# A graph-attention kernel: rows weighted in place, a plain one-hot as moving operand

### Which function is being tuned?

```python
h = relu(layernorm(x))
x_proj = (concat([h[src], efeats], 1) @ W_proj_w.T + W_proj_b).reshape(-1, H, D)
e = sum(x_proj * attn_vec, -1)
emax = segment_max(e, dst)
ex = exp(e - emax[dst])
denom = segment_sum(ex, dst)
m = (x_proj * (ex / denom[dst])[:, :, None]).reshape(-1, H * D)
h_neigh = segment_sum(m, dst)
o = relu((h_neigh + h) @ W_out_w.T + W_out_b)
out = x + layernorm(o) * ln_gamma + ln_beta
```

### What does the change do?

The rows of a window are multiplied by ex in place, once per window, behind the reading of the logits. The one-hot (now f32) goes to TensorE as it is: 20 moving columns for each tile instead of 80, and the four heads land on their own 32 partitions of one block. The denominators come from four more small products per window, with ex_sb (a second copy of ex, in SBUF, 4 columns for each tile) as the stationary operand; they land on partitions 0 to 3. One addition per window then covers both. The factor that rescales the carried node is needed for the four denominators too, so one small product (decay_turn) and one Exp on ScalarE bring it to partitions 0 to 3. The buffers sx and sx_sum and their waits are gone.

```diff
@@ -120,9 +120,8 @@
         dst_rel = sb("dst_rel", [P, RING, GT])
         logit = sb("logit", [P, H, GT])
         centred = sb("centred", [P, H, GT])
-        one_hot = sb("one_hot", [P, RING, GT, WIN], BF16)
-        sx = sb("sx", [P, 4, QT, H, WIN])
-        sx_sum = sb("sx_sum", [P, 2, 2, H, WIN])
+        one_hot = sb("one_hot", [P, RING, GT, WIN])
+        ex_sb = sb("ex_sb", [P, RING, GT, H])
 
         rows_flat = rows[:, :, :, :].rearrange("p r t c -> p (r t c)")
         o_back = rows_flat[:, 0:NT * P]
@@ -142,6 +141,7 @@
         max_back = ps_b[:, P:2 * P]
         bounds_max = ps_b[:, 2 * P:2 * P + NB]
         iota_f = ps_d[:, RING * P:RING * P + WIN]
+        decay_turn = ps_b[0:H, 2 * P + NB:2 * P + NB + 1]
         ex = ps_d[:, 0:RING * P].rearrange("p (r h t) -> p r h t", r=RING, h=H)
 
 
@@ -317,7 +315,7 @@
             sp.wait_ge(dve_group, NS + RING)
             for h in range(H):
                 sp.dma_start(recip[h * CH:(h + 1) * CH, :],
-                             acc[h * HD:h * HD + 1, 1, :].rearrange("p (c n) -> p c n", c=CH)).then_inc(den_rows, 16)
+                             acc[h:h + 1, 1, :].rearrange("p (c n) -> p c n", c=CH)).then_inc(den_rows, 16)
 
             def store_out(g, k):
                 sp.wait_ge(y_done, g + 1)
@@ -463,10 +463,12 @@
                 act.wait_ge(added, s * Q + windows)
                 nc.scalar.copy(logit[:, :, :], rows[:, r, :, D:ROW].rearrange("p j h -> p h j")).then_inc(packed, 1)
                 act.wait_ge(decay_in, s + 1)
-                act.wait_ge(rescaled, s + 1)
+                act.wait_ge(rescaled, 2 * s + 2)
                 nc.scalar.activation(decay[:, :], decay_log[:, :], ACT.Exp).then_inc(decay_done, 1)
                 act.wait_ge(centred_done, s + 1)
                 nc.scalar.activation(ex[:, r, :, :], centred[:, :, :], ACT.Exp).then_inc(ex_done, 1)
+                nc.scalar.activation(ex_sb[:, r, :, :].rearrange("p t h -> p h t"), centred[:, :, :], ACT.Exp).then_inc(ex_done, 1)
+                nc.scalar.activation(decay_h[:, :], decay_turn, ACT.Exp).then_inc(decay_done, 1)
 
             scale_ids(0, 0, 0)
             exps(0, 0, Q)
@@ -572,7 +574,9 @@
 
             def turn_maxima(s):
                 pe.wait_ge(max_done, s + 1)
-                nc.tensor.transpose(max_back, seg_max[:, :], ident[:, :]).then_inc(max_turned, 1)
+                pe.wait_ge(decay_in, s + 1)
+                nc.tensor.transpose(max_back, seg_max[:, :], ident[:, :])
+                nc.tensor.matmul(decay_turn, ident[:, 0:P:HD], decay_log[:, :], start=True, stop=True).then_inc(max_turned, 1)
 
             turn_logits(0)
             spread_bounds(0)
@@ -589,12 +593,15 @@
                     n = s * Q + q
                     if q == windows - 1 and after:
                         turn_logits(s + 1)
-                    pe.wait_ge(sum_done, n + 2)
+                    pe.wait_ge(weighted, n + 1)
+                    if q == 0:
+                        pe.wait_ge(hot_done, s + 1)
+                        pe.wait_ge(ex_done, s * 2 + 2)
                     if q % 2 == 0:
                         pe.wait_ge(in_acc, n + 2)
-                    window(r, q, q % 4, (q // 2) % 2)
+                    last = window(r, q, (q // 2) % 2)
                     if q % 2 or q == windows - 1:
-                        window_den(q - q % 2, 1 + q % 2, (q // 2) % 2).then_inc(pair_done, 1)
+                        last.then_inc(pair_done, 1)
                     if q + 2 < after:
                         project((s + 1) * Q + q + 2, q + 2, r1, it1)
 
@@ -612,26 +619,24 @@
                     with pe.Fori(WIN, width + 1, WIN):
                         done = pe.snap(passes, min_val=0, max_val=NS * NPAD)
                         for q in range(Q):
-                            pe.wait_ge(x_sum, done * Q + q + 1)
-                            window(r, q, q % 2, 0)
-                            window_den(q, 1, 0).then_inc(x_agg, 1)
+                            pe.wait_ge(x_go, done * Q + q + 1)
+                            window(r, q, 0).then_inc(x_agg, 1)
                         pe.reg_add(passes, passes, 1)
                 pe.drain().then_inc(pe_group, 1)
 
-            def window(r, q, k, bank):
-
-                first = (q % 2) * H * WIN
-                for j in range(QT):
-                    nc.tensor.matmul(ps_c[:, bank, first:first + H * WIN], rows[:, r, q * QT + j, 0:D],
-                                     sx[:, k, j, :, :].rearrange("p h n -> p (h n)"), start=j == 0, stop=j == QT - 1)
-
-            def window_den(q, count, bank):
-
-                first = (2 + q % 2) * H * WIN
-                return nc.tensor.matmul(ps_c[:, bank, first:first + count * H * WIN], ones[:, :],
-                                        sx_sum[:, bank, q % 2:q % 2 + count, :, :].rearrange("p w h n -> p (w h n)"),
-                                        start=True, stop=True)
-
+            def window(r, q, bank):
+
+                first = (q % 2) * WIN
+                for j in range(q * QT, q * QT + QT):
+                    nc.tensor.matmul(ps_c[:, bank, first:first + WIN], rows[:, r, j, 0:D], one_hot[:, r, j, :],
+                                     start=j == q * QT, stop=j == q * QT + QT - 1)
+                first += 2 * WIN
+                for j in range(q * QT, q * QT + QT):
+                    last = nc.tensor.matmul(ps_c[0:H, bank, first:first + WIN], ex_sb[:, r, j, :], one_hot[:, r, j, :],
+                                            start=j == q * QT, stop=j == q * QT + QT - 1)
+                return last
+
+            pe.wait_ge(acc_zero, 4)
             rounds(pe, group)
 
 
@@ -763,26 +767,18 @@
                 v.tensor_tensor(one_hot[:, r, :, :], iota_f.unsqueeze(1).to_broadcast([P, GT, WIN]),
                                 dst_rel[:, r, :].unsqueeze(2).to_broadcast([P, GT, WIN]), ALU.is_equal).then_inc(done, 1)
 
-            def make_sx(r, q, k, done):
-
-                v.tensor_tensor(sx[:, k, :, :, :],
-                                one_hot[:, r, q * QT:(q + 1) * QT, :].unsqueeze(2).to_broadcast([P, QT, H, WIN]),
-                                ex[:, r, :, q * QT:(q + 1) * QT].rearrange("p h t -> p t h").unsqueeze(3).to_broadcast([P, QT, H, WIN]),
-                                ALU.mult).then_inc(done, 1)
-
-            def sum_sx(k, done):
-                v.tensor_reduce(sx_sum[:, k // 2, k % 2, :, :], sx[:, k, :, :, :].rearrange("p t h n -> p h n t"),
-                                AX_X, ALU.add).then_inc(done, 1)
+            def weigh(r, q):
+
+                y = rows[:, r, q * QT:(q + 1) * QT, 0:D].rearrange("p t (h d) -> p t h d", h=H)
+                v.tensor_tensor(y, y, ex[:, r, :, q * QT:(q + 1) * QT].rearrange("p h t -> p t h").unsqueeze(3).to_broadcast(
+                    [P, QT, H, HD]), ALU.mult).then_inc(weighted, 1)
 
             def drain(k, node, done):
 
-                for h in range(H):
-                    mine = slice(h * HD, (h + 1) * HD)
-                    first = (k % 2) * H * WIN + h * WIN
-                    a = acc[mine, :, bass.ds(node, WIN)]
-                    last = v.tensor_tensor(a, a, ps_c[mine, k // 2, 0:4 * H * WIN].rearrange(
-                        "p (a b) -> p a b", a=2)[:, :, first:first + WIN], ALU.add)
-                last.then_inc(done, 1)
+                first = (k % 2) * WIN
+                a = acc[:, :, bass.ds(node, WIN)]
+                v.tensor_tensor(a, a, ps_c[:, k // 2, 0:4 * WIN].rearrange("p (a b) -> p a b", a=2)[:, :, first:first + WIN],
+                                ALU.add).then_inc(done, 1)
 
             def first_node(r, q):
                 base = P + 2 * GT + q * 2 * QT
@@ -858,11 +854,7 @@
 
             def spread_ex(s, r, q, after, r1, it1):
 
-                if q % 2 == 0:
-                    dve.wait_ge(pair_done, s * (Q // 2) + q // 2 + 1)
-                make_sx(r, q, q % 4, sx_done)
-                dve.wait_ge(sx_done, s * Q + q + 1)
-                sum_sx(q % 4, sum_done)
+                weigh(r, q)
 
                 for w in {Q - 2: (Q - 2, Q - 1), Q - 1: ()}.get(q, (q,)):
                     if w < after:
@@ -870,18 +862,19 @@
 
             def start_group(s, it, r, after):
 
-                dve.wait_ge(ex_done, s + 1)
-                dve.wait_ge(hot_done, s + 1)
+                dve.wait_ge(ex_done, s * 2 + 1)
                 for q in range(2):
                     spread_ex(s, r, q, after, (r + 1) % RING, it + (r + 1) // RING)
                 if not isinstance(s, int) or s > 0:
                     add_windows(s - 1, (r - 1) % RING, Q - 2, Q)
 
                 node = dve.value_load(ints_sb[0:1, r, NI - 1:NI], min_val=0, max_val=LEAD_DST)
-                dve.wait_ge(decay_done, s + 1)
+                dve.wait_ge(decay_done, 2 * s + 2)
                 dve.wait_ge(in_acc, s * Q + 4)
-                carried = acc[:, :, bass.ds(node, 1)]
+                carried = acc[:, 0, bass.ds(node, 1)]
```

(26 more changed lines are left out.)

### Where does the old version spend its time?

One profiled execution on the slowest core, in us unless ns is written; L12 is line 12 of the kernel. 1 busy time (PEld: TensorE's weight loads), 2 busy tenths in 40 slices (PEclk: granted clock), 3 DMA queues, 4 the chain that ended last, 5 costly groups with the idle time before them and its releaser, 6 DMA issues.

```text
span 2193.0 us, 29823 instructions
## 1 busy us (share of the span) xinstructions
PE 1542.1 (70%) x7457; PEld 1284.7 (59%) x7457; DVE 1369.5 (62%) x4558; ACT 143.5 (7%) x424; POOL 1585.5 (72%) x1672
## 2 busy tenths in 40 slices
PE   4477677677776776776777767767767777677663
PEld 3366566566665665665666656656656666566552
DVE  5366566666666665666666666656666666666566
ACT  5200000000000000000000000000000000000005
POOL 2677777777777777777777777777777777777715
PEclk9655555555555555555555555555555555555557
DMA  4523333333333333333333333333333333333312
GB/s 115 178 59 94 77 98 75 76 98 75 76 98 76 86 87 76 97 76 75 98 76 76 97 76 87 86 77 97 76 76 97 76 76 97 75 93 81 76 68 59
DMA packets 83343, 187.36 MB, mean 85 GB/s; under 512 B 28470, under 2 KB 49288, under 8 KB 76392
## 3 DMA queue, kind: packets, MB, share of 16 engines
q0 software_dynamic: 51584, 109.05, 22.6%
q1 hardware_dynamic: 29384, 70.75, 9.1%
q10 hardware_dynamic: 2208, 6.10, 0.9%
HBM read 175.95 MB, written 9.72 MB: 85 GB/s over the span
## 4 chain that ended last, share of the span: by engine, by line
POOL 69%; issue 24%; DVE 2%; PE 2%; ACT 1%; ACTq 1%; DMA 1%; DVEq 0%; POOLq 0%; SPq 0%
POOL rows L373 69%; ACT h_ring L433 0%; DVE stats L698 0%; PE ps_c L625 0%; PE ps_a L519 0%; ACTq L415 0%; PE ps_d L527 0%; PE ps_a L648 0%; DVE sx L768 0%; DVE acc L783 0%; DVE mv L701 0%; PE ps_b L527 0%; DMA rows<-acc 0%; POOL acc L399 0%; DMA ints_sb<-ints_in 0%
## 5 line engine op out<-in xcount | busy, mean ns | idle before, releaser
L373 POOL DMA_INDIRECT rows<-table,ints_sb x1612 | 1531.8, 950 | 498.0 <-issue 498.0
L625 PE MATMUL ps_c<-sx,rows 128*128 128x80 f32 x3224 | 802.5, 431 | 249.9 <-DVE sx_sum L774 249.9
L625 PEld LDWEIGHTS ps_c<-sx,rows 128*128 128x128 f32 x3224 | 717.7, 328 | 359.7 <-DVE sx_sum L774 281.6
L753 DVE TENSOR_TENSOR rows<-rows,ps_a 128x528 f32<-128x528 f32 x403 | 281.6, 699 | 405.9 <-DMA rows<-table,ints_sb 392.6
L554 PE MATMUL ps_a<-w_edge,ee_sb 64*128 64x132 f32 x3224 | 502.9, 463 | 17.8 <-DVE rows L753 16.9
L554 PEld LDWEIGHTS ps_a<-w_edge,ee_sb 64*128 64x128 f32 x3224 | 380.1, 321 | 107.0 <-issue 52.9
L783 DVE TENSOR_TENSOR acc<-acc,ps_c 32x40 f32 x1612 | 310.3, 192 | 125.1 <-DVE acc L783 70.4
L774 DVE TENSOR_REDUCE sx_sum<-sx 128x80 f32<-128x320 f32 x403 | 278.8, 692 | 13.9
L768 DVE TENSOR_TENSOR sx<-one_hot,ps_d 128x320 f32<-128x320 bf16 x403 | 195.0, 484 | 97.7 <-issue 62.6
L567 PE MATMUL ps_b<-ident,logit 128*128 128x128 f32 x51 | 24.2, 474 | 238.3 <-ACT logit L464 238.3
L631 PE MATMUL ps_c<-sx_sum,ones 128*128 128x160 f32 x404 | 165.6, 514 | 0.0
(11 more groups left out here) (98 smaller groups left out, 652.2 us busy)
## 6 DMA issues: line engine op xcount, KB each, us to landing
ee_sb<-ee_in SPq DMA_DIRECT2D x51, 1024.0 KB, 5.5
rows<-table,ints_sb POOLq DMA_INDIRECT x1612, 2.6
ints_sb<-ints_in SPq DMA_DIRECT2D x51, 128.5 KB, 2.1
table<-rows SPq DMA_DIRECT2D x12, 264.0 KB, 2.8
o_dram<-rows ACTq DMA_DIRECT2D x1, 3136.0 KB, 10.5
rows<-o_dram SPq DMA_DIRECT2D x1, 3136.0 KB, 11.9
out<-x_sb SPq DMA_DIRECT2D x12, 256.0 KB
x_sb<-x_in SPq DMA_DIRECT2D x1, 512.0 KB, 4.6
```

The source lines that it names most:

```text
L373: pool.indirect_dma_start(out=rows[:, r, j, :], out_offset=None, in_=table, in_offset=bass.IndirectOffsetOnAxis(ap=ints_sb[:, r, SRC_COLS. ...
L625: nc.tensor.matmul(ps_c[:, bank, first:first + H * WIN], rows[:, r, q * QT + j, 0:D], sx[:, k, j, :, :].rearrange("p h n -> p (h n)"), sta ...
L753: v.tensor_tensor(g, g, ps_a[:, q % 2, :, 0:2 * ROW], ALU.add).then_inc(added, 1)
```

### What were the times without the change?

| | before |
|---|---|
| median time | 2194.51 us |
| profiled execution: its time | 2195.13 us |
| profiled execution: span | 2193.0 us |
| GpSimd busy | 1585.5 us (72%), x1672 |
| TensorE busy | 1542.1 us (70%), x7457 |
| VectorE busy | 1369.5 us (62%), x4558 |
| ScalarE busy | 143.5 us (7%), x424 |
| chain that ended last, largest shares | POOL 69%, issue 24% |
| granted TensorE clock, 200 to 1000 us and 1000 to 2000 us | 0.50 |
| start of the last gather | 2086.98 us |

### Faster or slower?

Run time stayed within half a per cent, down by 0.49%.

Five runs of the changed kernel have a median of 2182.67 us (2179.97 to 2188.28), against 2194.36 us for five of the kernel before: a ratio of 0.9951, 95% interval 0.9932 to 0.9971. Nine more runs of it later had a median of 2184.81 us against 2194.26 us, 0.9967 (0.9957 to 0.9978). So the change saves 9 to 12 us of 2194.

The account below looks back on a forecast made before the run. GpSimd's issue of 1612 gathers, together 2030 us, was taken to bound the edge part. Tail savings of about 7, 2 and 0.6 us, less about 0.6 us, sum to 9 us, giving 2185.5 us, range 2179 to 2193 us.

Parts of the forecast that it names:

- leaves the gathers alone; I count nothing for the 50 full groups: Full groups of the edge part: the change takes work from TensorE and VectorE only, so no saving is counted there.
- the way to a slower kernel: In-place multiply lengthens a gather's issue: 0.05 us on each of 403 windows, 20 us less the 9, 2205 us; slower 0.06.
- Eight windows of the second last group save about 7 us: Tail: 2.0 us a window against roughly 3 before, about 2.4 once pairs flow; eight windows save about 7 us.
- without waiting for rows: Tail: the second last group's eight windows, then the last group's three, run behind the last gather's start without waiting for rows.
- should cost 0.15 us instead of 0.25: TensorE passes of a window: each costs 0.15 us with 20 columns instead of 0.25 with 80, about 1.2 us a window.
- The small products for the denominators: Eight small passes per window: 0.4 to 1.2 us, estimated between the few columns they carry and a full pass.
- The last group's three windows and the last addition, less the added Exps: End of tail: three windows save 2 us, shorter last addition 0.6; second Exp, turned decay and its Exp return about 0.6.
- The tail in all: Behind the last gather's start: the whole gain shows here, 9 us, with 4 to 13 us either way.

### Why the forecast of 2185.5 us held, and where its steps missed

The forecast was 2185.5 us, faster, from a gain of 9 us that was to lie in the tail alone. Measured were 2182.67 us, and 2184.81 us in a second set of runs. The time and its direction held; two steps of the sum did not, and their errors offset each other by luck.

- **The cause.** The main cause is in two halves of about equal size. The end of the edge part, behind the last gather, is shorter: from the start of the last gather to the end of the last addition into the accumulator 34.0 us became 29.5 us. And the row of 1612 gathers, which GpSimd issues one after the other and which bounds the kernel, takes 2017.9 us (2016.3 in a second trace) instead of 2022.1 us, for 3.1 to 4.0 us because fewer gathers are lengthened by VectorE instructions that they meet. The rest of it is open. When the mask instructions and the first scan were changed so that they use PSUM too, in the kernel before and in the changed one, the two ended only 5.2 us apart instead of 9 to 12, with equal stretches of gathers (2012.7 and 2013.4 us). With VectorE's old product and sum put back in the full groups alone, read by nothing, the changed kernel took 2190.15 us.
- **The change "leaves the gathers alone; I count nothing for the 50 full groups": this step failed.** No gather waits for TensorE or VectorE, as I read; but each takes longer when it starts while VectorE's masks or backward scan run. 65 long gathers with 7.1 us of excess became 38 with 4.0 us, and all 20 that met the scan went. With the five mask instructions run twice in each group the changed kernel took 2194.76 us, the time of the kernel before. I had named this mechanism, but as the way to a slower kernel and for the in-place multiply. That multiply did no harm: the gathers beside it took 945.6 ns on average.
- **"Eight windows of the second last group save about 7 us": this term was mis-sized, 1.9 us.** I had set 2.0 us a window against "roughly 3", while the row beside it said 4.84 us for a pair, 2.42 a window. Measured is 2.19 us. Nor do eight windows run there "without waiting for rows": the first one's product starts 2.3 us ahead of the last gather (2084.68 against 2086.98 us), and the fourth comes behind the last gathered rows. Five windows, from the fourth's first product to the product of the bounds, took 12.22 us before (2094.60 to 2106.82) and 11.04 us after (2091.81 to 2102.85), 1.2 us less; the fourth window started 0.7 us sooner behind the last gather. It could not start much sooner: in the changed kernel the last rows land 3.26 us after that gather starts, and VectorE then adds them and prepares the next group's masks and one-hot (2088.28 to 2091.08 us) ahead of the window's multiply.
- **A pass with 20 columns instead of 80 "should cost 0.15 us instead of 0.25": wrong, the columns saved nothing.** The 0.25 us was an eighth of a recorded length of 2.00 us, in which the last pass runs out alone. Passes overlap, and one starts 0.213 us behind the other in both kernels, as do the loads of 128 stationary columns, eight of which fill 1.78 us. Eight passes and the step to the denominators took 1.75 us a window before (3.50 us a pair) and take 1.83 us after. A pair became 0.47 us shorter (4.84 to 4.37 us) because the denominators and the wait for the sum took 1.34 us and the new denominators take 0.72 us. The Trainium skill, page "TensorE: Matmul & The Clock Gate", section "LDWEIGHTS (loading the stationary operand)", says that a load costs by its columns and not by its depth. The small products agree as to the columns: eight loads of 4 columns fill 0.29 us. Its formula would give 107 ns for 128 columns, by an estimate from that page; in the traces a load starts 213 ns behind the one ahead of it at a granted clock of 0.50, the level of 1.2 GHz, and that decides.
- **The small products for the denominators** were put at 0.4 to 1.2 us a window. They take 0.36 us on the chain, just under the low end of what was put down for them.
- **The last group's three windows and the last addition, less the added Exps**, were to save 2.0 us; they saved 2.6 us (10.68 to 8.04 us from the start of the last group's Exp to the end of the last addition). One piece of it is the way from that Exp to the first pass, 1.66 us with the product and the sum ahead of it and 1.10 us with the multiply alone. The turned decay costs next to nothing: from the bounds' product to the Exp 3.52 us became 3.56 us. The second Exp starts 0.09 us ahead of the multiply, runs beside it and ends first.
- **The tail in all** thus gave 4.5 us where 9 were expected, and the gathers about as much again. Run to run the part ahead of the first gather varied (63.4 and 67.0 us in two traces of one kernel), so single traces don't give the whole difference of the medians.

What stays open: the ordinary, undisturbed gather took 945.8 ns on average before, 945.3 and 944.9 ns in two traces of the changed kernel, and 943.4 to 943.5 ns in three of the edited ones, up to 4 us over 1612 gathers. That follows neither the masks' edit (it is 943.4 ns too where they run twice) nor VectorE's load, and no run explains it. The kernel before has one trace only, and two traces of the changed kernel differ by 1.6 us in the gathers' stretch, so the gathers' half of the gain is 4 to 6 us and no sharper than that.

### What carries over to other kernels?

Where one engine's row of equal issues bounds a kernel, work taken off the others is worth what it shortens behind the last issue, so size it there, from the spacing of whole windows in that stretch. Then look at the spread of the issues themselves: here 65 of 1612 were long, and a change of neighbours' timing alone moved 3 us. For short moving operands, take the price of a pass from the distance of starts in a row of them, and not from the recorded length, and look at how long the stationary loads fill before counting on fewer columns.

### What did the runs show of the hardware?

- VectorE mask instructions of 0.27 us each lengthen a gather that they meet from 0.95 us to as much as 1.19 us, and what counts is how far they reach into it: a backward scan that begins 0.11 us ahead of the gather and ends 0.37 us into it makes it 1.13 us; one that began 0.32 us ahead (1037.28 us, the gather at 1037.60 us, kernel before) left it at 0.95 us, as did one that ended 0.07 us ahead of it. In the kernel before, the lengthened gathers end 0.75 to 0.77 us behind the end of the scan that they met (scan ends of 0.20 to 0.38 us into the gather, gathers of 0.96 to 1.14 us). Giving that scan one PSUM input ended the long gathers beside it (20 to none), although 16 scans still ran as far into a gather.
- Once it was the other way round: a scan that began 0.09 us ahead left the gather at 0.95 us and took 0.55 us itself instead of 0.48 us.
- f32 passes in a row with 128 stationary columns start 0.213 us apart at a granted clock of 0.50, with 20 moving columns as with 80.
- One VectorE addition over 128 partitions x 40 elements takes 0.20 us, and over 32 partitions x 40 the same 0.20 us: four by head are 0.82 us.
- A VectorE load of 420 us less changed the mean gather by 2 ns (950 to 948).
